# Out projections, row slots and DMA order between attention and the feed-forward part of a transformer layer

**Profile.** How to read it: one execution, slowest core, us unless ns; L and a number is a source line. 1 busy time by engine, 2 the same in 40 slices (tenths; PEclk the granted TensorE clock), 3 DMA queues, 4 the chain that set the end, 5 groups by cost and what they waited for, 6 DMA issues and landing times.

```text
span 2544.2 us, 55356 instructions; the slowest of 8 cores (2500.5 to 2544.2 us)
## 1 busy us (share of the span) xinstructions
PE 2295.2 (90%) x21617; PEld 1282.8 (50%) x21617; DVE 712.0 (28%) x1544; ACT 1321.8 (52%) x1452; POOL 537.6 (21%) x726
## 2 busy tenths in 40 slices
PE   4898989898988897788899999999999999989998
PEld 3556565656565655545555444444444444444443
DVE  6622222222222222225552222222222222212221
ACT  4799999999999999995231110011111111111111
POOL 0001111111111111111011000133333333324331
PEclk9999999999999999999899999999999999999999
DMA  8756677666666667888984237626746642862282
GB/s 271 138 104 109 101 106 106 105 104 100 103 101 103 99 98 124 162 183 195 222 182 83 74 122 235 224 38 175 190 132 203 199 98 35 286 174 38 38 231 31
DMA packets 82174, 344.74 MB, mean 136 GB/s; under 512 B 38256, under 2 KB 38672, under 8 KB 64304
## 3 DMA queue, kind: packets, MB, share of 16 engines
q0 software_dynamic: 59328, 264.64, 51.9%
q1 hardware_dynamic: 16352, 67.84, 9.0%
q10 hardware_dynamic: 6240, 8.72, 1.3%
HBM read 803.74 MB, written 161.48 MB: 379 GB/s over the span
## 4 chain that ended last, share of the span: by engine, by line
PE 60%; ACT 13%; issue 11%; DMA 6%; DVE 5%; another core or an unknown queue 3%; DVEq 1%; ACTq 1%; SPq 0%; POOL 0%; POOLq 0%
ACT PT L770 13%; PE PS L1558 11%; PE PS L1573 9%; PE PS L1045 8%; PE PS L1583 8%; PE PS L715 7%; PE PS L730 5%; PE PS L1090 4%; DMA x2s<-XL 4%; PE PS L659 3%; PE PS L666 2%; DMA bv<-bv 1%; PE PS L1552 1%; DMA XBG<-x2s,TOKW 1%
## 5 line engine op out<-in xcount | busy, mean ns | idle before, releaser
L770 ACT ACTIVATE PT<-PS,NEGG 128x1024 bf16<-128x1024 f32 x1024 | 1035.5, 1182 | 11.8 <-PE PS L715 11.4
L1630 ACT ACTIVATE SILH<-PS 128x512 bf16<-128x512 f32 x156 | 93.3, 598 | 863.2 <-PE PS L1573 812.8
L715 PE MATMUL PS<-QP,KP 64*128 64x256 bf16 x4096 | 316.6, 273 | 97.3 <-ACT PT L770 92.8
L730 PE MATMUL PS<-VA,PT 128*128 128x65 bf16 x8192 | 341.9, 194 | 11.8 <-DVE CPB L810 8.9
L730 PEld LDWEIGHTS PS<-VA,PT 128*128 128x128 bf16 x8192 | 281.4, 98 | 127.1 <-issue 126.5
L1558 PE MATMUL PS<-W2S,HTB 128*128 128x512 bf16 x1248 | 282.0, 379 | 31.9 <-DVE HTB L1649 31.0
L1573 PE MATMUL PS<-W13S,XBT 128*128 128x512 bf16 x1248 | 296.5, 381 | 0.0
L1583 PE MATMUL PS<-W13S,XBT 128*128 128x512 bf16 x1248 | 295.0, 379 | 0.0
L715 PEld LDWEIGHTS PS<-QP,KP 64*128 64x128 bf16 x4096 | 169.3, 94 | 232.7 <-issue 219.0
L299 POOL DMA_DIRECT2D w13b<-w13f x256 | 124.6, 487 | 577.9 <-DMA w13b<-w13f 569.7
L1045 PE MATMUL PS<-XL2T,SW 128*128 128x512 bf16 x1024 | 228.1, 385 | 2.6 <-DVE HT L1191 2.6
(11 more groups left out here) (165 smaller groups left out, 1851.5 us busy)
## 6 DMA issues: line engine op xcount, KB each, us to landing
w13b<-w13f POOLq DMA_DIRECT2D x256, 256.0 KB, 4.8
w2b<-w2f POOLq DMA_DIRECT2D x128, 256.0 KB, 5.8
XT<-x_kv SPq DMA_DIRECT2D x16, 1024.0 KB, 15.1
wsb<-wsf POOLq DMA_DIRECT2D x14, 1024.0 KB, 9.2
SW<-wsb SPq DMA_DIRECT2D x14, 1024.0 KB, 10.2
XY<-x_kv SPq DMA_DIRECT2D x16, 512.0 KB, 18.0
yscr<-XY SPq DMA_DIRECT2D x16, 512.0 KB, 20.3
x2s<-XL SPq DMA_DIRECT2D x16, 512.0 KB, 14.4
```

The costliest lines, as they stand in the source:

```text
L715: mm = TE.matmul(PS[:, b + a, 256 * d:256 * d + 256], K[64 * a:64 * a + 64, k:k + 128], Q[64 * a:64 * a + 64, 256 * t:256 * t + 256], star ...
L730: mm = TE.matmul(PS[:, 6, 65 * i:65 * i + 65], E["PT"][:, g % NPT, o:o + 128], V[:, 2 * j + d, v:v + 65], start=(j + d + i == 0), stop=(j ...
L770: AC.activation(E["PT"][:, g % NPT, :], PS[:, 2 * (g % 3):2 * (g % 3) + 2, :].rearrange("p a q -> p (a q)"), AF.Exp, bias=E["NEGG"][:, P:P ...
```

**Starting point.**

- time before, median of 3 runs: 2528.32 us (2526.63 to 2685.06)
- profiled execution, its own time: 2545.74 us
- its span, the slowest of 8 cores: 2544.2 us (cores 2500.5 to 2544.2)
- busy: TensorE, VectorE, ScalarE, GpSimd: 2295.2, 712.0, 1321.8, 537.6 us
- granted clock of TensorE, by core: 0.983 to 0.987

**Task.**

```python
def _L0_attn_ref(x, w_qkv, b_qkv, w_o, b_o):      # 16 heads of 64
    q, k, v = ...                                 # x @ w_qkv.T + b_qkv
    attn = softmax(einsum('blhc,bmhc->bhlm', q, k) * SCALE)
    heads = einsum('bhlm,bmhc->blhc', attn, v).reshape(b, l, d)
    return einsum('bld,ed->ble', heads, w_o) + b_o + x
def _L0_ffn_ref(x, Wr, rb, W1, W2, W3, Ws1, Ws2, Ws3):
    logits = einsum('bsd,de->bse', x, Wr) * SCALE
    ...                                           # top 2 of 8 experts, softmax weights
    expert_out = ...                              # (x@W1[e] * silu(x@W3[e])) @ W2[e]
    hs = (x @ Ws1) * silu(x @ Ws3)                # shared expert
    return weighted sum of expert_out + hs @ Ws2
x = x + _L0_attn_ref(layernorm(x), ...)           # x is (4, 4096, 1024) f32
x = x + _L0_ffn_ref(layernorm(x), ...)
```

**Modification.** Pair 7 takes 15 out projections in place of 8, each in two cycles (5 and 4 matmuls) in place of three cycles of 3; their cycles and those of the roots are set anew. The last 64 expert casts wait until all 32 out projections have been taken out of PSUM. SyncE loads shared weight tiles 0, 1 and 2 in pair 6, then row blocks 0 to 3, waits for the fixed part of the bias, loads row blocks 4 to 7, and then shared weight tiles 3 to 9; before, it loaded tiles 0 and 1, row blocks 0 to 3, tiles 2 to 9, and row blocks 4 to 7. XL has three slots in place of two. The row stretch has 17 out projections in place of 24: one, and then two ahead of each of the first 8 transposed row blocks; the other 8 row blocks each come behind one step of the shared expert, where before only the last 4 did.

```diff
+NOUT = 15
-        for i in range(8):
-            first = 25 + 8 * (i // 2) + 3 * (i % 2)
-            units.append(((first, UNIT), "o", i, [(first + c, 3) for c in range(3)]))
+        for i in range(NOUT):
+            first = 26 + 8 * (i // 3) + 2 * (i % 3)
+            units.append(((first, UNIT), "o", i, [(first, 5), (first + 1, 4)]))
-    sb("XL", [128, 2, 1024], F32, kf + 147456)
+    sb("XL", [128, 3, 1024], F32, kf + 147456)
...
     for k in range(NCAST_E):
+        if k == NCAST_E - 64:
+            GP.wait_ge(S["t2"], 32 - NOUT)
...
# unit_pe
+        if (kind, i, x) == ("o", 8, 0):
+            TE.wait_ge(S["free"], turned(59))
-            mm = project(nc, E, ps, 0, i // 2, i % 2, x, x + quanta)
+            mm = project(nc, E, ps, i // 8, i // 2 % 4, i % 2, x, x + quanta)
# attn_sync
-    for k in range(2):
-        if k == 1:
-            SY.wait_ge(S["swl"][0], 16)
+    for k in range(3):
+        if k >= 1:
+            SY.wait_ge(S["swl"][k - 1], 16)
         SY.dma_start(out=E["SW"][:, k, :], in_=ws[k]).then_inc(S["swl"][k], 16)
...
-    for k in range(2, 10):
-        if k >= 3:
-            SY.wait_ge(S["swl"][k - 1], 16)
+    SY.wait_ge(S["ee"], 1)
+    for j in range(4, 8):
+        SY.wait_ge(S["xy"][j - 1], 16)
+        SY.dma_start(out=E["XY"][:, j, :], in_=x_rows(E, j)).then_inc(S["xy"][j], 16)
+    for k in range(3, 10):
+        SY.wait_ge(S["swl"][k - 1], 16)
         SY.dma_start(out=E["SW"][:, k, :], in_=ws[k]).then_inc(S["swl"][k], 16)
# attn_dve
-            if c in (448 + 40, 448 + 56):
-                roots_o(nc, E, S, 0, 1 if c == 448 + 40 else 3)
+        if c in (448 + 41, 448 + 49):
+            roots_o(nc, E, S, 0, 1 if c == 448 + 41 else 3)
+        if c == 448 + 57:
+            roots_o(nc, E, S, 1, 1)
# post_sync
-    SY.wait_ge(S["ee"], 1)
-    for s in range(4, 8):
-        SY.dma_start(out=E["XY"][:, s, :], in_=x_rows(E, s)).then_inc(S["xy"][s], 16)
     for k in range(16):
...
-        SY.dma_start(out=x3[k], in_=E["XL"][:, k % 2, :]).then_inc(S["xst"][k % 2], 16)
+        SY.dma_start(out=x3[k], in_=E["XL"][:, k % 3, :]).then_inc(S["xst"][k % 3], 16)
# post_pe (post_act and post_dve follow it)
-    for t in range(3):
-        for j in range(4):
-            k = 4 * t + j
-            out_unit(t + 1, j, 0)
-            out_unit(t + 1, j, 1)
...
-    for j in range(4):
-        first(j)
-        transposes(12 + j)
-        router(11 + j)
-    first(4)
+    out_unit(NOUT)
+    for k in range(8):
+        for u in out_units(k):          # 16 + 2k, 17 + 2k
+            out_unit(u)
...
+        transposes(k)
+        if k >= 1:
+            router(k - 1)
+    for j in range(8):
+        first(j)
+        transposes(8 + j)
+        router(7 + j)
+    first(8)
# post_act
-        if k >= 2:
-            AC.wait_ge(S["tt"], 2 * k - 2)
-            AC.wait_ge(S["xst"][k % 2], 16 * (k // 2))
+        if k >= 3:
+            AC.wait_ge(S["tt"], 2 * k - 4)
+            AC.wait_ge(S["xst"][k % 3], 16 * (k // 3))
```

More of the change, by code:

```diff
@@ L157, in memory @@
     sb("QP1", [128, 2048], BF16, kf + 153600)
-    sb("CPB", [128, 2, 128], BF16, kf + 157696)
-    sb("RZ", [128, 4], F32, kf + 159744)
+    sb("CPB", [128, 2, 128], BF16, kf + 159744)
+    sb("RZ", [128, 4], F32, kf + 160768)
     sb("LR", [128, 2, 512], BF16, kf + 161792)
@@ L221, in semaphores @@
         S[s] = nc.alloc_semaphore("s_" + s)
-    for s, n in (("castE", 2), ("xin", 8), ("wf", 2), ("wkq", 2), ("wvp", 2), ("xy", 8), ("yst", 8), ("xst", 2), ("swl", 14), ("yb", 4), ("out", 4)):
+    for s, n in (("castE", 2), ("xin", 8), ("wf", 2), ("wkq", 2), ("wvp", 2), ("xy", 8), ("yst", 8), ("xst", 3), ("swl", 14), ("yb", 4), ("out", 4)):
         S[s] = [nc.alloc_semaphore(f"s_{s}{i}") for i in range(n)]
@@ L862, in evac @@
         else:
-            evac_o(nc, E, S, 0, i // 2, i % 2, ps, S["free"], False)
+            evac_o(nc, E, S, i // 8, i // 2 % 4, i % 2, ps, S["free"], False)
     def fixed_split():
@@ L955, in first_row, with out_units @@
     return 1 + 2 * (i % 2), (i - 32) // 2
+def out_units(k):
+    return 16 + 2 * k, 17 + 2 * k
 def second_bank(q):
@@ L984, in post_sync @@
             SY.dma_start(out=E["XY"][:, k - 2, :], in_=x_rows(E, k + 6)).then_inc(S["xy"][k - 2], 16)
-    SY.wait_ge(S["to"], 24)
+    SY.wait_ge(S["to"], 32 - NOUT)
     SY.dma_start(out=E["iota"][:], in_=E["d_iota"][:]).then_inc(S["io"], 16)
@@ L1001, in post_pe, with out_unit @@
     SW = E["SW"]
-    def out_unit(t, j, h):
-        i = 8 * (t - 1) + 2 * j + h
-        if i % 8 == 0:
+    def out_unit(u):
+        t, j, h = u // 8, u // 2 % 4, u % 2
+        i = u - NOUT
+        if u % 8 == 0:
             TE.wait_ge(S["free"], turned(57 + 2 * t))
@@ L1021, in transposes @@
                 mm = TE.transpose(PS[:, b + h, 128 * c:128 * c + 128],
-                                  E["XL"][:, k % 2, 128 * dc:128 * dc + 128], E["identf"][:])
+                                  E["XL"][:, k % 3, 128 * dc:128 * dc + 128], E["identf"][:])
             mm.then_inc(S["tt"], 1)
@@ L1039, in first @@
         if i < 2:
-            TE.wait_ge(S["t2"], 24)
+            TE.wait_ge(S["t2"], 32 - NOUT)
         else:
@@ L1047, in first @@
             mm.then_inc(S["hw"], 1)
-    for t in range(3):
-        for j in range(4):
-            k = 4 * t + j
-            out_unit(t + 1, j, 0)
-            out_unit(t + 1, j, 1)
[L1054 to L1060, removed]
-    for j in range(4):
+    out_unit(NOUT)
+    for k in range(8):
+        for u in out_units(k):
+            out_unit(u)
+        if k == 0:
+            TE.wait_ge(S["cp"], 64)
+            TE.wait_ge(S["free"], UTOT)
+            turn_pe(nc, E).then_inc(S["unit"], 1)
+        transposes(k)
+        if k >= 1:
+            router(k - 1)
+    for j in range(8):
         first(j)
-        transposes(12 + j)
-        router(11 + j)
-    first(4)
+        transposes(8 + j)
+        router(7 + j)
+    first(8)
     router(15)
-    for i in range(5, 64):
+    for i in range(9, 64):
         first(i)
-        if i == 8:
+        if i == 12:
             route_pe(nc, E, S)
-        if i == 18:
+        if i == 22:
             TE.wait_ge(S["oh"], 1)
@@ L1102, in norm @@
         AC.wait_ge(S["tx"], k // 2 + 1)
-        if k >= 2:
-            AC.wait_ge(S["tt"], 2 * k - 2)
-            AC.wait_ge(S["xst"][k % 2], 16 * (k // 2))
-        AC.activation(E["XL"][:, k % 2, :], E["XY"][:, k % 8, :], AF.Identity,
+        if k >= 3:
+            AC.wait_ge(S["tt"], 2 * k - 4)
+            AC.wait_ge(S["xst"][k % 3], 16 * (k // 3))
+        AC.activation(E["XL"][:, k % 3, :], E["XY"][:, k % 8, :], AF.Identity,
                       bias=E["RS"][:, 16 + k:17 + k],
@@ L1135, in post_act @@
     norm(1)
-    for k in range(12):
+    norm(2)
+    for k in range(8):
         columns(k)
-        norm(k + 2)
-    for j in range(4):
+        norm(k + 3)
+    for j in range(8):
         silu(j)
-        columns(12 + j)
-        norm(14 + j)
-    for i in range(4, 64):
+        columns(8 + j)
+        norm(11 + j)
+    for i in range(8, 64):
         silu(i)
-        if i == 8:
+        if i == 12:
             AC.wait_ge(S["mb"], 2)
@@ L1162, in post_dve, with out_unit @@
     PS = E["PS"]
-    def out_unit(t, j, h):
-        i = 8 * (t - 1) + 2 * j + h
+    def out_unit(u):
+        i = u - NOUT
         VE.wait_ge(S["to"], i + 1)
-        evac_o(nc, E, S, t, j, h, PS[:, i % 4, :], S["t2"])
+        evac_o(nc, E, S, u // 8, u // 2 % 4, u % 2, PS[:, i % 4, :], S["t2"])
     def columns(k):
@@ L1188, in product @@
         if i == 16:
-            for s in range(2):
-                VE.wait_ge(S["xst"][s], 16 * 8)
+            for s in range(3):
+                VE.wait_ge(S["xst"][s], 16 * (6 if s == 0 else 5))
         VE.tensor_tensor(out=E[f"HT{t}"][:, hc, :], in0=E["TH"][:, i % 2, :],
@@ L1194, in post_dve @@
     scaled(63)
[L1195 to L1205, removed]
+    out_unit(NOUT)
+    for k in range(8):
+        for u in out_units(k):
+            out_unit(u)
+        if k == 0:
+            turned_copy(63, UTOT)
+        columns(k)
+        if k >= 1:
+            logits(k - 1)
+    for j in range(8):
         product(j)
-        columns(12 + j)
-        logits(11 + j)
-    product(4)
+        columns(8 + j)
+        logits(7 + j)
+    product(8)
     logits(15)
@@ L1213, in post_dve @@
     routing = itertools.chain(route_slots(nc, E, S), route_table(nc, E, S))
-    for i in range(5, 64):
+    for i in range(9, 64):
         product(i)
-        if 8 <= i < 16:
+        if 12 <= i < 20:
             for _ in range(7):
                 next(routing, None)
-        if i == 16:
+        if i == 20:
             for _ in routing:
                 pass
-        if i == 18:
+        if i == 22:
             route_read(nc, E, S)
@@ L1473, in experts_pool @@
     GP.wait_ge(S["pad"], 16)
-    for r in range(2):
-        GP.wait_ge(S["xst"][r], 16 * 8)
+    for r in range(3):
+        GP.wait_ge(S["xst"][r], 16 * (6 if r == 0 else 5))
```

**Effect.** The kernel now needs 0.59% less time.

| | before | changed kernel |
|---|---|---|
| median of all its runs | 2606.69 us of 4 runs (2528.32 of the first 3) | 2512.93 us of 4 runs |
| lowest | 2526.63 us | 2512.15 us |
| profiled execution, its own time | 2545.74 us | 2512.15 us |
| span of each core | 2500.5 to 2544.2 us | 2486.4 to 2510.6 us |

The ratio of the changed kernel to the one before is 0.9941, with a 95% interval from 0.9913 to 0.997: about 15 us less. The ratio rests on two times of the kernel before (2526.63 and 2528.32 us) and three of the changed one (2512.15, 2512.70 and 2513.16 us); in the later runs beside the experiments the kernel before lay between 2520.57 and 2555.46 us.

A forecast was written before the change was run, and what follows sets the result against it. ScalarE was taken to bound the head pairs, and waits for stores sharing DMA engines with casts the row stretch. 13.7 us moved, less 1, plus 9 recovered, made about 22 us: 2506 us, between 2490 and 2522.

The forecast's parts named there:

- Seven out projections under ScalarE, 13.7 us off: Last head pair: seven projections of nine 0.217 us matmuls leave the row stretch and fit into TensorE's spare time, 13.7 us off.
- the 1 us given back for it: Last head pair: 1 us subtracted from the 13.7 us gained by moving seven out projections there.
- 9 us recovered of 28 us of idle time and lost clock: Row stretch: idle time and lost clock cost some 28 us; after the expected stall and VectorE's pace about 9 are recovered.
- the 6 us in 20: Row stretch: TensorE's idle time and lost clock together cost about 6 us in 20, judged by two profiled stretches.
- A stall of about 10 us at the beginning, for the ninth row block: Row stretch's beginning: VectorE wants the ninth row's reload at once, but it issues only behind the first row's store; about 10 us.
- VectorE sets the pace behind it: Row stretch behind the first stall: VectorE, needing nearly as long per row as TensorE, sets the pace; no separate size.
- A third slot shortens the chain of stores: Row stretch: a third slot, with held casts and early rows 4 to 7, shortens the chain of stores; no separate size.
- The held casts end later at no cost: Expert casts: held back, they end some 70 us later, still ahead of the first expert weights' use, at no cost.
- Shared weights queue ahead of the stores: SyncE: shared weights 3 to 9 end 40 us after the last pair, and casts end too late for experts: 2540 us.

**Why the prediction had the side right and the size too large.**

The change shortened the kernel by about 15 us (0.9941 of the time before, 0.9913 to 0.997), where 22 us were forecast. The main cause of the measured gain is that the last 64 expert casts no longer share the DMA engines with the stores and reloads behind the last head pair. Held back alone, with everything else as in the kernel before, they take 19.1 us off the time from the last exponential to the first expert matmul (457.4 to 438.3 us, mean of 8 cores). The rest of the change gives 8.2 us of that back (446.5 us). The old order of the work, with two row slots, and the changed kernel's order, with three, each with and without the casts held, make a square:

| last exponential to first expert matmul, us | casts free | casts held |
|---|---|---|
| old order | 457.4 | 438.3 |
| new order | 472.9 | 446.5 |

The new order costs 15.5 us in the first column and 8.2 in the second, although it moves 13.7 us of matmuls out of this part. By whole times held casts alone are at 0.9958 of the kernel before (0.9918 to 0.9999); that interval overlaps the whole change's, so the order between the two rests on the parts in the traces. What there was to recover stands in the row stretch of the kernel before, on its slowest core (length, busy us of PE, PEld, DVE, ACT and POOL, granted clock, DMA share, GB/s):

```profile
1163.00:1290.00 127.00, 114.03 (x680) 72.01 (x681) 70.95 (x183) 41.94 (x55) 13.13 (x27) 0.89 0.98 220
```

Point by point:

- **Seven out projections under ScalarE, 13.7 us off.** The work left, and the last pair did not get longer, so the 1 us given back for it was not needed (last exponential at 1169.3 us before, 1165.9 after; two kernels with the old head pairs had it at 1167.2 and 1167.4, so part of those 3.4 us is scatter, and the rest is not traced to a cause). With 8 projections there in place of 15 and all else as changed, the part took 453.4 us against 446.5. So this term was about twice too large: 6.9 us of the 13.7 showed. The seven, done in the stretch, seem to fill time that otherwise goes into waits for reloads (VectorE waited 14.3 us for them with 8, and 23.4 with 15, on core 3).
- **9 us recovered of 28 us of idle time and lost clock.** The 28 does not follow from the 6 us in 20 it was taken from, which over 131 us make 39. But the size was near: the row above, of the kernel before, has TensorE busy for 114.03 of 127 us at 0.89 of its clock, which leaves 25.5. The 9 us did not come in the changed kernel: 10.9 us gained in all is less than the work removed. They were there to be had, as held casts alone recovered 19.1 us.
- **A stall of about 10 us at the beginning, for the ninth row block.** This is the step that failed. The wait was seen, and taken for one that comes once; it came again every two row blocks. The new order runs out projections eight row blocks ahead of the transposes, with eight row blocks in SBUF, so each reload hangs on a norm, and the norm on transposes that wait for an earlier reload: a loop of two row blocks whose first turn takes 27.4 us and the next two 18.3 and 17.3, 8.9 us for a row block, where TensorE needs 6.5. Issuing the reload one turn earlier puts three row blocks in the loop, and took 15.2 us off (446.5 to 431.3 us); with that the new order is 7.0 us ahead of held casts alone, not 8.2 behind. Taking the third slot away leaves one row block in it, and put 46.7 us on.
- **VectorE sets the pace behind it.** Not by being full: in 1203 to 1223 us it was busy 11.40 of 20 us, and 15.77 in the kernel that only holds its casts. Its work counts as a link of the loop, 8.0 of the 17.3 us of a turn.
- **A third slot shortens the chain of stores.** Alone in the old kernel it did nothing (131.4 against 131.0 us for the row stretch), as the DMA engines were full (share 0.98 of 1163 to 1290 us before, 0.95 with the slot) and each store landed later, 21.2 us in place of 12.3. In the new order it is worth 46.7 us, but as room for ScalarE to run ahead.
- **The held casts end later at no cost.** They did, if by 45 to 71 us and not always the 70 expected: the last was issued at 1435 to 1444 us, where it was at 1373 to 1394, and, in the new order, the time from the last router matmul to the first expert matmul is 312.8 us with the casts held or free.
- **Shared weights queue ahead of the stores.** This was the forecast's way to a slower kernel. On core 3 the last of them was issued at 1145.5 us and the first store at 1145.9, and on every core the last by 1154.2, before the last pair's end: no cost.

The Trainium skill, DMA: Bandwidth & Descriptors, section Issuing engines are not separate DMA queues, says that transfers started by the scalar, sync or GpSimd engine run on the same 16 engines and interleave. The traces agree: with GpSimd's casts held and nothing changed on SyncE, SyncE's stores land in 3.5 us and not 12.3.

Not settled: the moved projections were not tried in the old order, nor was the early load of row blocks 4 to 7 apart from the rest; of the 15 us of whole time, 10.9 stand between the last exponential and the first expert matmul, and the rest is not traced to the change; and the 15.2 us of the earlier reload stand in the parts of one profiled execution and in no interval of whole times.

**What to carry to other kernels.**

When a buffer is refilled inside a pipeline, write down which step each refill waits for and follow it until it comes back to an earlier refill: the number of items in that loop, times the work per item, must exceed the loop's latency. Running a producer further ahead of its consumer shrinks that number if the buffer stays the same. Hold background transfers back where transfers are on the critical path before adding slots: a slot more on full DMA engines brought nothing here.

**What the runs showed of the hardware.**

- Two cast pieces in flight on GpSimd's queue (256 KB written each) made another queue's 512 KB stores take 3.5 times as long to land: 12.3 against 3.5 us (medians on core 3 of the kernel before, without and with the last casts held).
- A third such store in flight beside them brought no more throughput: 21.2 us to landing in place of 12.3, at 211 GB/s against 224 in 1163 to 1290 us.
- TensorE's granted clock followed its waits. In 1163 to 1290 us on core 3 it was 0.97 with the casts held in the old order, 0.95 with the earlier reload, 0.93 before, 0.89 in the changed kernel, 0.78 with the casts free in the new order and 0.72 with two slots: the less TensorE was busy (120.68 and 121.27 of the 127 us in the first two, 81.96 in the last), the more of the stretch it was granted 1.2 and not 2.4 GHz. In the changed kernel 16 router matmuls took 3.21 us shortly behind a wait of 7.9 us and 1.69 us later on, so a wait cost more than its own length.
